# Reordering GpSimd's gathers, adjacency loads and layer-norm steps in a graph attention kernel

## The chip, the cores and the metric

One core of a Trainium2 chip runs the whole program. The metric is the device time of one execution in microseconds; lower is better. A profiled execution gives the span from the first to the last instruction and one row for each instruction.

## The reference

One layer of graph attention with a feed-forward part, for 2048 nodes of 256 features, 8 heads of 32. Cut to what matters:

```python
hs = layer_norm(relu(norm(x)));  ht = layer_norm(h_target)
q = (ht @ Wq + bq) / sqrt(32);  k = hs @ Wk + bk;  v = hs @ Wv + bv      # [2048, 8, 32]
logits = where(adj != 0, q . k, -1e30)                                   # [8, 2048, 2048]
ctx = softmax(logits) @ v
y = layer_norm(ht + ctx @ Wo + bo)
out = x + y + gelu(y @ W1) @ W2
```

The adjacency matrix is sparse and random: a row has a handful of neighbours (the diagonal is always set, the density is 0.2% from each side).

## The kernel before

The kernel computes K and V of all nodes first, stores them to memory as rows of 512 numbers, and then works on 16 tiles of 128 target nodes. For a tile it does not form the 2048 logits of each node; it finds out which neighbours each node has and fetches their K and V rows with indirect DMAs.

**Finding neighbours.** An adjacency tile (128 x 2048) is loaded by GpSimd's queue (`load_adj`, L451) into one of four places. ScalarE squares and counts it (`square`, L651), TensorE packs it into words (`put_in_words`, L1391, two tiles at a time), VectorE splits the words by level (`find_levels`, L944 to L951), sorts out up to 24 keys for each node (`rank_keys`) and turns them into row numbers (`make_index`). A node's first 11 neighbours are its own slots. Neighbours beyond 11 are moved to lanes of a twelfth, shared slot (`share_a`, `take_offsets`, `own_places`, `take_shared`), whose row numbers are `far_index`.

**Gathers.** GpSimd issues one indirect DMA for each slot, twelve for each tile, 128 rows of 2 KB each, into `near`, a ring of 3 tiles (`gather`, L540). Before the gathers of tile n, `free_ring(n)` waits until VectorE has used up tile n-3 (`weighed`) and the row numbers of its pair exist. The gather of the shared slot waits for `far_index`. A load of tile m waits until the words of the tiles that held its place are made (`worded >= m//2 - 1`).

**Rounds.** Five engines run hand-written programs in step; round n is, on VectorE: product of query and K rows of the 11 own slots (`score`, L1101), product for the shared slot (L1105), the reciprocal of tile n-1's sums (L1137), the sum over 32 features (L1112), some shared-slot work of a later pair, the clamp (L1122), and the product of V rows with the exponentials (`weigh`, L1130). In even rounds the layer-norm moments of the two tiles before follow (`measure`, L1142 and L1144) and then a level search for the pair four tiles ahead; in odd rounds a ranking. ScalarE makes the exponentials and copies, TensorE sums the weighted rows (`sum_up`, L1469), applies Wo (L1487, L1490), and works the feed-forward part of an earlier pair (L1513, L1527).

**Layer norm of y.** `root_pair(e)`, four small operations on GpSimd (L482, L485, L488, L491), turns the moments of tiles 2e and 2e+1 into scale and shift. It waits for `measured`, from VectorE's round 2e+2. ScalarE's `norm_pair(e)` (L736) waits for it at the end of that round, and TensorE's `turn_y(e)` for that.

**GpSimd's order.** After the preamble, for tiles 0 and 1: ring wait, twelve gathers; between them one load. Then a loop over pairs: for tile n and for tile n+1, the ring wait, eleven gathers, a load of tile n+5 or n+6, the shared slot's gather; then `root_pair` for the pair before. All of these stand in one queue in program order. SyncE's queue carries the x rows of the last addition and the output, and is not touched.

Of the kernel before, what the change touches and what calls it, by code (L numbers as in the profile page):

```python
# [30 lines left out]
SLOTS = 11  # L31
# [9 lines left out]
def graph_attention(nc, x, adj, nodemask, h_target, ln1_scale, ln1_bias, Wq, bq, Wk, bk, Wv, bv, Wo, bo,  # L41
# [4 lines left out]
    ST = S // P  # L46
# [18 lines left out]
    with ExitStack() as ctx:  # L65
# [287 lines left out]
        def pair_in(n, first):  # L353
            e = (n - first) // 2
            return e if (n - first) % 2 == 0 and 0 <= e < NP else None
# [13 lines left out]
        def normed_in(n):  # L369
            return pair_in(n, 2)  # L370
# [8 lines left out]
            return pair_in(n, 6)  # L379

        FIRST_SQUARES = 5
        FIRST_ADJ = 5

        @block.sync
        def _(sp):
# [61 lines left out]
        def _(pool):  # L447
            def load_adj(m):
                if m >= TILES:
                    pool.wait_ge(worded, m // 2 - 1)  # L450
                pool.dma_start(adjacency[:, m % TILES, :], adj_rows[m]).then_inc(adj_in[m % TILES], 16)  # L451
# [26 lines left out]
            def root_pair(e):  # L478
                pool.wait_ge(measured, MEASURE_STEPS * 2 * (e + 1))
                if e >= 2:  # L480
                    pool.wait_ge(normed_y, 2 * (e - 1))
                nc.gpsimd.tensor_scalar(rstd_y[:, e % 2], moments_y[:, e % 2, :, 1:2], EPS, None, ALU.add  # L482
                                        ).then_inc(rooted_y, 1)
                pool.wait_ge(rooted_y, ROOT_STEPS * e + 1)
                nc.gpsimd.tensor_tensor(rstd_y[:, e % 2], rstd_y[:, e % 2], minus_half[:, 0:2, None], ALU.pow  # L485
                                        ).then_inc(rooted_y, 1)
                pool.wait_ge(rooted_y, ROOT_STEPS * e + 2)
                nc.gpsimd.tensor_tensor(shift_y[:, e % 2], moments_y[:, e % 2, :, 0:1], rstd_y[:, e % 2], ALU.mult  # L488
                                        ).then_inc(rooted_y, 1)
                pool.wait_ge(rooted_y, ROOT_STEPS * e + 3)  # L490
                nc.gpsimd.tensor_scalar(shift_y[:, e % 2], shift_y[:, e % 2], -1.0, None, ALU.mult  # L491
                                        ).then_inc(rooted_y, 1)
# [40 lines left out]
            def gather(n, slots):  # L533
                for s in slots:
                    if s == SLOTS:
                        pool.wait_ge(shared, SHARE_STEPS * (n // 2) + 13)
                        ids = far_index[:, n:n + 1]
                    else:
                        ids = index[:, n, s:s + 1]
                    pool.indirect_dma_start(  # L540
                        out=near[:, n % RING, s, :], out_offset=None, in_=kv_saved,
                        in_offset=bass.IndirectOffsetOnAxis(ap=ids.bitcast(U32), axis=0),
                        bounds_check=S - 1, oob_is_err=False
                    ).then_inc((far_in if s == SLOTS else near_in)[n % RING], 16)

            def free_ring(n):
                if n < RING:
                    for parity in range(2):
                        pool.wait_ge(kv_stored[parity], KV_STORES[parity])
                else:  # L550
                    pool.wait_ge(weighed, n - RING + 1)
                pool.wait_ge(indexed, 2 * (n // 2) + 2)
# [3 lines left out]
            load_adj(TILES + 2)  # L556
            free_ring(1)
            gather(1, range(PLACES))
            for n in range(2, ST + 1, 2):
                for m in (n, n + 1):  # L560
                    if m < ST:
                        free_ring(m)
                        gather(m, range(SLOTS))
                    if m + FIRST_ADJ < ST:
                        load_adj(m + FIRST_ADJ)
                    if m < ST:
                        gather(m, (SLOTS,))
                root_pair(normed_in(n))

            general = load_flag(pool, "pool")  # L570
            with pool.If(general):
# [1100 lines left out]
```

## Time and profile before

| | us |
|---|---|
| median of 3 runs | 382.99 (381.94 to 383.11) |
| the profiled execution | 381.94 |
| its span, first to last instruction | 380.2 |
| TensorE busy | 332.2 (87%) |
| VectorE busy | 301.1 (79%) |
| GpSimd busy | 237.8 (63%) |
| ScalarE busy | 170.2 (45%) |

A busy share counts instructions that run; time in which an engine waits or issues is left out. Matmuls are pipelined, so a busy TensorE is not one at its peak. Of GpSimd's time, the 176 gathers of own slots took 177.7 us at 1010 ns each, with 57.2 us idle in front of them, 54.2 of it put down to "issue", time in which the engine waited for nothing that the profile shows.

### The profile page before, as it was taken

The page shows a single profiled execution, that of the slowest core. Times are in us where ns is not written, and L with a number is a line of the kernel's source. Part 1 is how long each engine was busy: PE and PEld are TensorE (multiplying, and loading weights), DVE is VectorE, ACT ScalarE, POOL GpSimd, SP SyncE. Part 2 cuts the span into 40 slices and gives each one's busy share as a digit, 9 for nine tenths or more (in the row PEclk, how much of TensorE's full clock was granted, in tenths as well). Part 3 has the DMA queues.
Part 4 walks back from the last instruction along what each step waited for, and adds up shares of the span by engine and source line. Part 5 has one row for each costly group of instructions (what it writes and reads, how often), then busy time and mean ns, then how long its engine had stood idle before and what let it go on. Part 6 is the DMA issues. An engine that isn't in the chain of part 4 may idle for free.

```text
span 380.2 us, 5345 instructions
## 1 busy us (share of the span) xinstructions
PE 332.2 (87%) x1654; PEld 276.9 (73%) x1654; DVE 301.1 (79%) x678; ACT 170.2 (45%) x407; POOL 237.8 (63%) x303
## 2 busy tenths in 40 slices
PE   3899997519577599999999998999999999999984
PEld 1588886408466488888887787878788887788874
DVE  5977897398999997899999998998998959562110
ACT  4999856301323347154545623471632525343210
POOL 6664037777778787777777777777777777300100
PEclk9999999956999789999999999999999999999998
DMA  7996969697787766667775876673656547201000
GB/s 232 288 262 244 241 217 294 182 301 209 191 257 182 207 147 193 148 166 191 192 176 145 213 200 178 148 235 100 170 149 180 152 116 218 67 0 55 0 29 32
DMA packets 31158, 65.64 MB, mean 173 GB/s; under 512 B 5370, under 2 KB 15894, under 8 KB 31128
## 3 DMA queue, kind: packets, MB, share of 16 engines
q0 software_dynamic: 17696, 49.27, 49.6%
q1 hardware_dynamic: 13408, 15.99, 12.6%
q8 instruction: 15, 0.25, 0.3%
q14 instruction: 15, 0.12, 0.1%
q10 hardware_dynamic: 24, 0.01, 0.0%
HBM read 76.82 MB, written 6.29 MB: 219 GB/s over the span
## 4 chain that ended last, share of the span: by engine, by line
PE 31%; DVE 29%; POOL 16%; issue 12%; DMA 7%; ACT 2%; POOLq 0%; DVEq 0%; ACTq 0%
POOL near L540 15%; DVE logits L1112 8%; PE turned L1527 8%; DVE near L1101 6%; PE wide L1513 5%; DMA near<-kv_saved,far_index 5%; PE lines L1469 4%; PE lines L1344 4%; PE turned L1345 3%; DVE values L1130 3%; PE small L1391 2%; DVE left L948 1%; DVE top L944 1%; DMA near<-kv_saved,index 1%; DVE result L1153 1%
## 5 line engine op out<-in xcount | busy, mean ns | idle before, releaser
L540 POOL DMA_INDIRECT near<-kv_saved,index x176 | 177.7, 1010 | 57.2 <-issue 54.2
L1469 PE MATMUL lines<-values,ident 128*128 128x264 f32 x352 | 84.6, 398 | 9.4 <-DVE values L1130 7.5
L1469 PEld LDWEIGHTS lines<-values,ident 128*128 128x128 f32 x352 | 67.7, 196 | 23.5 <-issue 12.0
L1101 DVE TENSOR_TENSOR near<-near,lines 128x2816 f32<-128x2816 f32 x16 | 49.3, 3080 | 19.5 <-DMA near<-kv_saved,index 19.5
L1513 PE MATMUL wide<-yT,w 128*128 128x256 f32 x256 | 61.0, 389 | 0.0
L1527 PE MATMUL turned<-w,hidden 128*128 128x256 f32 x256 | 58.5, 382 | 2.6 <-DVE result L1153 2.6
L1130 DVE TENSOR_TENSOR values<-near,small 128x3072 f32<-128x3072 f32 x16 | 53.6, 3351 | 2.5 <-ACT small L716 2.5
L1527 PEld LDWEIGHTS turned<-w,hidden 128*128 128x128 f32 x256 | 47.5, 190 | 10.9 <-DVE result L1153 5.0
L1112 DVE TENSOR_REDUCE logits<-near 128x96 f32<-128x3072 f32 x16 | 53.6, 3347 | 0.0
L1513 PEld LDWEIGHTS wide<-yT,w 128*128 128x128 f32 x256 | 48.8, 195 | 6.4
L729 ACT ACTIVATE context<-lines,sums_inverse 128x32 f32<-128x32 f32 x128 | 24.6, 307 | 43.3 <-DVE sums_inverse L1137 43.3
L651 ACT ACTIVATE adjacency<-adjacency 128x2048 bf16<-128x2048 bf16 x16 | 30.5, 1907 | 0.0
L736 ACT ACTIVATE y<-y,shift_y,rstd_y 128x256 f32<-128x256 f32 x16 | 8.7, 593 | 45.4 <-POOL shift_y L491 45.4
L753 ACT ACTIVATE hidden<-wide 128x512 f32<-128x512 f32 x32 | 19.6, 612 | 19.3 <-PE wide L1513 19.0
L660 ACT COPY lines<-q_rows 128x256 f32<-128x256 f32 x16 | 6.4, 402 | 37.7 <-DVE near L1105 37.7
L1391 PE MATMUL small<-adjacency,powers 128*128 128x256 bf16 x128 | 15.8, 278 | 5.3 <-ACT adjacency L651 5.3
L1344 PE MATMUL lines<-wkv,hsT 128*128 128x256 f32 x64 | 19.3, 384 | 0.9 <-ACT hsT L624 0.9
L540 POOL DMA_INDIRECT near<-kv_saved,far_index x16 | 16.4, 1025 | 4.9 <-issue 4.9
L1345 PE MATMUL turned<-wkv,hsT 128*128 128x256 f32 x64 | 19.0, 379 | 0.0
L1361 PE MATMUL turned<-wq,ht 128*128 128x256 f32 x64 | 15.7, 388 | 3.2 <-ACT ht L643 3.2
L1391 PEld LDWEIGHTS small<-adjacency,powers 128*128 128x128 bf16 x128 | 12.5, 100 | 7.6 <-ACT adjacency L651 6.0
L482 POOL TENSOR_SCALAR rstd_y<-moments_y 128x2 f32<-128x2 f32 x8 | 2.2, 281 | 24.0 <-DVE moments_y L1144 23.5
(148 smaller groups left out, 509.8 us busy)
## 6 DMA issues: line engine op xcount, KB each, us to landing
adjacency<-in_adj POOLq DMA_DIRECT2D x16, 512.0 KB, 7.8
kv_saved<-kv_out SPq DMA_DIRECT2D x3, 1024.0 KB, 6.5
near<-kv_saved,index POOLq DMA_INDIRECT x176, 3.7
ht<-in_L_gnn_h_target SPq DMA_DIRECT2D x4, 512.0 KB, 18.5
w<-in_L_gnn_W SPq DMA_DIRECT2D x2, 1024.0 KB, 9.3
xr<-in_x SPq DMA_DIRECT2D x8, 256.0 KB, 4.7
out<-result SPq DMA_DIRECT2D x8, 256.0 KB, 3.0
xs<-in_x SPq DMA_DIRECT2D x3, 512.0 KB, 6.4
```

The costliest lines, as they stand in the source:

```text
L540: pool.indirect_dma_start(out=near[:, n % RING, s, :], out_offset=None, in_=kv_saved, in_offset=bass.IndirectOffsetOnAxis(ap=ids.bitcast(U ...
L651: nc.scalar.activation(adjacency[:, m % TILES, :], adjacency[:, m % TILES, :], ACT.Square, accum_out=squares[:, m:m + 1]).then_inc(squared, 1)
L729: nc.scalar.activation(context[:, hs], acc[:, hs], ACT.Copy, scale=sums_inverse[:, n, h:h + 1]).then_inc(divided, 1)
L1101: nc.vector.tensor_tensor(rows, rows, query_ps[:, None, :].to_broadcast([P, SLOTS, D]), ALU.mult).then_inc(scored, 1)
L1112: nc.vector.tensor_reduce(logits[:], near[:, n % RING, :, 0:D].rearrange("p s (h i) -> p s h i", i=HD), AX_X, ALU.add).then_inc(scored, 1)
L1130: nc.vector.tensor_tensor(values[:, :, 0:D].rearrange("p s (h i) -> p s h i", i=HD), near[:, n % RING, :, D:2 * D].rearrange("p s (h i) -> ...
L1344: pe.matmul(lines[:, n % 2, 0:D], rows, wkv[:, d, 0:D], start=(d == 0), stop=(d == DC - 1))
L1345: mm = pe.matmul(turned[:, n % 2, 0:D], rows, wkv[:, d, D:2 * D], start=(d == 0), stop=(d == DC - 1))
L1391: mm = pe.matmul(words, powers[:, b, :], adjacency[:, at:at + 2, b * P:(b + 1) * P], start=(b == 0), stop=(b == ST - 1))
L1469: pe.matmul(acc, ident[:], values[:, s, :], start=(s == 0), stop=False)
L1513: mm = pe.matmul(wide[:, f % 2, half * 2 * P:(half + 1) * 2 * P], w1[:, d, fs], yT[:, e % 2, d, :], start=(d == 0), stop=(d == DC - 1))
L1527: pe.matmul(dst, hidden[:, f, ts], w2[:, f, :], start=(f == 0), stop=False)
```

## The change

The number of tiles by which loads run ahead of gathers (`FIRST_ADJ`) goes from 5 to 7, and GpSimd's loop over pairs has another order. With S(n) for the eleven gathers of tile n, F(n) for its shared slot's gather, A(m) for the load of tile m and R(e) for `root_pair(e)`, the stream behind the gathers of tile 1 was

    S2 A7 F2 S3 A8 F3 R0 | S4 A9 F4 S5 A10 F5 R1 | ... | S14 F14 S15 F15 R6 | R7

and becomes

    A7 S2 A8 | S3 F2 A9 S4 A10 R0 F3 | S5 F4 A11 S6 A12 R1 F5 | ... | S15 F14 R6 F15 | R7

with the same waits ahead of each item. Nothing else is changed.

```diff
-        FIRST_ADJ = 5
+        FIRST_ADJ = 7
...
             gather(1, range(PLACES))
-            for n in range(2, ST + 1, 2):
-                for m in (n, n + 1):
-                    if m < ST:
-                        free_ring(m)
-                        gather(m, range(SLOTS))
-                    if m + FIRST_ADJ < ST:
-                        load_adj(m + FIRST_ADJ)
-                    if m < ST:
-                        gather(m, (SLOTS,))
-                root_pair(normed_in(n))
+            for n in range(0, ST + 1, 2):
+                if 0 < n < ST:
+                    free_ring(n + 1)
+                    gather(n + 1, range(SLOTS))
+                    gather(n, (SLOTS,))
+                if n + FIRST_ADJ < ST:
+                    load_adj(n + FIRST_ADJ)
+                if n + 2 < ST:
+                    free_ring(n + 2)
+                    gather(n + 2, range(SLOTS))
+                if n + 1 + FIRST_ADJ < ST:
+                    load_adj(n + 1 + FIRST_ADJ)
+                e = normed_in(n)
+                if e is not None:
+                    root_pair(e)
+                if 0 < n < ST:
+                    gather(n + 1, (SLOTS,))
```

## Rows read from the trace of the kernel before

**Rows 1.** Page, part 1: busy us (share of the span) xinstructions of each engine.

```profile
PE 332.2 (87%) x1654; PEld 276.9 (73%) x1654; DVE 301.1 (79%) x678; ACT 170.2 (45%) x407; POOL 237.8 (63%) x303
```

**Rows 2.** Waits of GpSimd: what waited <- for what: us in total, times, longest.

```profile
POOL near L540 <- issue: 59.0, 182, 2.8
POOL rstd_y L482 <- DVE moments_y L1144: 23.5, 1, 23.5
...
POOL near L540 <- DVE owner_T L1038: 1.2, 4, 0.3
```

**Rows 3.** Timeline of GpSimd: start us, duration us, instruction, idle before and releaser.

```profile
87.36 1.00 POOL L540 DMA_INDIRECT near<-kv_saved,index  x1 [0.30 <-issue]
...
102.44 1.04 POOL L540 DMA_INDIRECT near<-kv_saved,far_index  x1 [0.30 <-issue]
...
118.73 1.04 POOL L540 DMA_INDIRECT near<-kv_saved,far_index  x1 [0.30 <-issue]
...
122.39 1.24 POOL L540 DMA_INDIRECT near<-kv_saved,index  x1 [0.48 <-issue]
...
157.17 1.15 POOL L540 DMA_INDIRECT near<-kv_saved,index  x1 [0.53 <-issue]
...
323.82 0.99 POOL L540 DMA_INDIRECT near<-kv_saved,index  x1 [0.30 <-issue]
...
325.12 1.00 POOL L540 DMA_INDIRECT near<-kv_saved,far_index  x1 [0.30 <-issue]
```

**Rows 4.** Timeline of VectorE, rounds 2 to 6, 14 and 15.

```profile
109.97 0.42 DVE L1105 TENSOR_TENSOR near<-near,lines 128x256 f32<-128x256 f32 x1
...
119.42 0.18 DVE L1144 BATCH_NORM_AGGREGATE moments_y<-stats_y 128x2 f32<-128x6 f32 x1
...
126.92 0.41 DVE L1105 TENSOR_TENSOR near<-near,lines 128x256 f32<-128x256 f32 x1
...
142.75 0.41 DVE L1105 TENSOR_TENSOR near<-near,lines 128x256 f32<-128x256 f32 x1
...
155.24 0.42 DVE L944 TENSOR_SCALAR top<-small 128x256 int32<-128x256 int32 x1 [0.69 <-PE small L1391]
...
178.06 0.41 DVE L1105 TENSOR_TENSOR near<-near,lines 128x256 f32<-128x256 f32 x1
...
313.80 0.41 DVE L1105 TENSOR_TENSOR near<-near,lines 128x256 f32<-128x256 f32 x1
...
323.40 0.18 DVE L1144 BATCH_NORM_AGGREGATE moments_y<-stats_y 128x2 f32<-128x6 f32 x1
...
327.90 3.09 DVE L1101 TENSOR_TENSOR near<-near,lines 128x2816 f32<-128x2816 f32 x1 [4.32 <-DMA near<-kv_saved,index]
...
330.90 0.41 DVE L1105 TENSOR_TENSOR near<-near,lines 128x256 f32<-128x256 f32 x1
```

**Rows 5.** Waits of VectorE for gathers.

```profile
DVE near L1101 <- DMA near<-kv_saved,index: 19.5, 5, 8.7
...
DVE near L1105 <- DMA near<-kv_saved,far_index: 1.3, 2, 1.0
```

**Rows 6.** Chain that ended last: start us, us, what.

```profile
102.44 7.50 DMA near<-kv_saved,far_index
...
323.82 3.98 DMA near<-kv_saved,index
```

**Rows 7.** All gathers, issue to landing.

```profile
DMA to landing us min/median/max: 2.5/3.7/7.7
```

**Rows 8.** Windows: busy us of each engine, TensorE's granted clock, DMA.

```profile
78.00:84.00 6.00, 0.00 (x0) 0.00 (x0) 5.93 (x10) 0.46 (x2) 4.61 (x5) 0.50 0.85 273
```

**Rows 9.** Timeline of TensorE: sums of tiles 0 and 1, last work of round 1.

```profile
85.24 8.11 PE L1469 MATMUL lines<-values,ident 128*128 128x264 f32 x22 [7.55 <-DVE values L1130]
...
102.46 5.13 PE L1469 MATMUL lines<-values,ident 128*128 128x264 f32 x22 [1.56 <-issue]
...
108.24 1.97 PE L1361 MATMUL turned<-wq,ht 128*128 128x256 f32 x8
```
## The prediction

> **What bounds the kernel now.** Names used: S(n) is the eleven gathers of tile n's own slots, F(n) the gather of its twelfth, shared slot, A(m) an adjacency load, R(e) the four small GpSimd operations behind the layer norm of pair e, and p(n) the moment at which VectorE starts its second product of round n, the one that needs F(n). I read the busy shares first: GpSimd is busy 63% and VectorE 79% [rows 1], which by itself accuses neither. The waits of GpSimd say more: ahead of the gathers it lost 59.0 us in 182 pieces to "issue", about 0.3 us for each gather, and what it waited for VectorE there came in pieces of 0.3 us; its only long wait for the layer norm's moments is a single one of 23.5 us, after the last gather [rows 2]. So from the first gather to the last GpSimd never stands still for a reason: it is a conveyor. One gather takes 1.30 us from start to start (323.82 to 325.12), twelve gathers and a load 16.3 us (102.44 to 118.73), a pair with its two loads and its R 34.8 us (122.39 to 157.17) [rows 3].
>
> VectorE runs in step behind it. Its pair of rounds took 32.8 us at first (109.97 to 142.75) and 35.3 us next (142.75 to 178.06), and ahead of round 15 it sat idle 4.32 us until the gathers had landed [rows 4]; all such waits are 19.5 us in five, the longest, 8.7, being round 0's [rows 5]. The chain of waits says the same at its two ends: F(2) was issued at 102.44 and landed 7.50 later, at 109.94, and p(2) is 109.97; the last gather of S(15) went out at 323.82, landed 3.98 later, and VectorE resumed at 327.90 [rows 4, 6]. Nothing in GpSimd's stream is ahead of VectorE by as much as a tile of gathers.
>
> **What the change does to this conveyor.** No instruction is added or removed. The order per pair was S(n) A F(n) S(n+1) A F(n+1) R, and becomes S(n+1) F(n) A S(n+2) A R F(n+1). Three edits:
>
> 1. F(n) of an even tile moves behind S(n+1): eleven gathers, 11 x 1.30 = 14.3 us later.
> 2. F(n+1) of an odd tile moves behind S(n+2) and behind R, again 14.3 us of gathers plus R. R waits for moments that VectorE makes at the end of round n.
> 3. Loads run two tiles further ahead. Each lengthens the stream by about 0.6 us wherever it stands (16.3 less 12 x 1.30, rounded), and there are as many. A load has a wait of its own, for TensorE's words of the tiles whose place it takes, and with two tiles less distance this one can bite; A(8) and the odd loads ask for words of a round that is long over, A(10), A(12) and A(14) for those of the round that runs. The good side: F(n) no longer stands right behind a load. SyncE's and ScalarE's queues issue what they did.
>
> Start. F(1) ends where it did; A(7) pushes S(2) from 87.36 to 88.0, S(2) ends at 102.3, A(8) makes it 102.9, S(3) ends at 117.2, where F(2) is issued: 14.8 us later than the 102.44 of before [rows 3]. For the landing I take 3.98, the row with no load before it; ends for this cost are the least and the greatest landing of all gathers, 2.5 and 7.7 us [rows 7]. So p(2) = 121.2 instead of 109.97: +11.2. The round's moments were ready 9.6 us after p(2) (119.60) [rows 4], so now 130.8. Meanwhile GpSimd does A(9), S(4), A(10) until about 134.0 and finds the moments ready; R and the step to the next gather take 2.4 us (118.73 to 122.39, less a gather) [rows 3], so F(3) goes out at 136.4 and lands about 5 us later (a load stands 3 us before it, so between 3.98 and 7.50), 141.4. VectorE's level search and its first product would have let it go on at 130.8 + 7.3 = 138.1 (126.92 less 119.60) [rows 4]: a new stall of 3.3 us, and p(3) = 141.4 against 126.92, +14.5.
>
> Middle. From there neither side can catch up or run away: GpSimd's pair is still 34.8 us and VectorE's 33 to 35, nearly all of it work. But GpSimd now meets VectorE. At R of round 2 it has a margin of 3.2 us (134.0 against 130.8); VectorE's next pair, 35.3, is longer than its own 34.8. In round 4 the load comes first: p(4) = 141.4 + 15.8 = 157.2 (142.75 less 126.92), and the level search had TensorE's words at 155.24, 12.5 us after p(4) [rows 4], so now at 169.7. GpSimd stands at A(12) at 168.2 (from F(3), 136.4: S(5), F(4), A(11), S(6), that is 24 gathers and a load, 31.8), waits 1.5 us for the words, and R, whose moments came just before them, follows. In round 6, and for the moments alone in rounds 8 to 14, I take 0 to 0.3 us each: 2 us in total for the stream up to F(14), bounds 0 and 5. Queued behind such a wait are R, F(n+1) and S(n+3); VectorE waits for F(n+1), and so a loop closes: round n, R, F(n+1), round n+1. The ring costs nothing: S(n+2) needs the weighted values of round n-1, which VectorE makes ahead of the moments, within 9.6 us of p(n-1). ScalarE's normalisation waits for R as before, with the next round's query copy, context and exponentials behind it; they are wanted only once p(n+1) is past.
>
> End. Up to F(14) the stream holds all that it held up to F(15) but one gather: 325.12 - 1.30 = 323.8, plus 2.0 of waits = 325.8. The 323.8 is the firm part: no ordering of VectorE can make it earlier. F(14) lands at 329.8 = p(14), against 313.80. Moments 9.8 us later (313.80 to 323.58): 339.6. A tenth of a microsecond and R's 2.4: F(15) goes out at 342.1 and lands at 346.1 = p(15); the first product of round 15 is done by 342.7, so VectorE stalls 3.4 us here, in place of the 4.32 that goes. Before, p(15) was 330.90 [rows 3, 4]: +15.2. Behind p(15) nothing is changed, so the 49.3 us from there to the end of the span stay. Span 380.2 + 15.2 = 395.4; the profiled execution took 381.94, 1.7 more than its span, so 397.1; it was 1.05 below the median of the runs shown, hence 398.2, rounded to 398.
>
> The least: last landings of 2.5 and no waits give p(15) = 323.8 + 2.5 + 9.8 + 2.5 + 2.5 = 341.1, +10.2, a time of 393.2. The most: landings of 7.7 and 5 us of waits, 323.8 + 5 + 7.7 + 9.8 + 2.5 + 7.7 = 356.5, +25.6, 408.6; but the row with no load ahead makes 3.98 far the likelier landing.
>
> On that landing the Trainium skill, DMA: Bandwidth & Descriptors, section "Anatomy of one DMA - SWDGE (gpsimd) path", has a formula of about 2.0 us plus bytes over 436,000 per us. For a gather of 128 rows of 2 KB that makes an estimate of 2.6 us, against the 3.98 of [rows 6]; the sum would then be 2.8 us lower, 395.4. I go by the row.
>
> **Rivals.**
>
> *The odd gather closes a slow loop* (12%). F(3), F(5) and F(7) have a load 3 us ahead of them. If they land as F(2) did, 7.5 us after issue [rows 6], each of these rounds loses 2 to 3 us more, and since VectorE has no slack it keeps them: +6, 404. For it: landing behind a load was slow. Against: the load has a 3 us start now.
>
> *The clock of TensorE* (9%). TensorE's work of round 1 ended at 110.2 [rows 9], and what follows needs p(2), now 121.2: it will stand idle for some 12 us. In a stretch of this kind it had no matmul and a granted clock of 0.50, the 1.2 GHz level [rows 8], and the 22 matmuls of the sum after it took 8.11 us where they take 5.13 at full clock [rows 9]. That is 3.0 us, hidden in round 2, as the sum is wanted only after p(3). If it lasts into the busier rounds 3 and 4 it costs 3 us once or twice: 401 to 404.
>
> *The other side: the gathers come ahead* (3%). With S(n+1) and S(n+2) issued before F and R, the first products find their rows ready, and the four waits after round 0, 19.5 - 8.7 = 10.8 us [rows 5], go: 372. It decides if GpSimd has idle time in front of the gathers that the new order fills. It has none beyond pieces of 0.3 us [rows 2], so the rows come no sooner than the stream allows.
>
> *Hidden anyway* (2%). If VectorE's second product had a tile of slack, nothing is seen: 383. Against it p(2), 0.03 us behind the landing [rows 4, 6].
>
> **How the numbers follow.** The forecast, 398, has 74%, its own range 393.5 to 401.5. The two slower rivals reach 404, which I cut at 403.5; the two others together have 5% and are left out. Range 393.5 to 403.5. A difference of 0.3% is what a measurement of this kernel can tell from none: faster 3%, same 2%, slower 95%.
>
> **What would show it.** In the profile after: VectorE's second product of round 2 starts near 121 and waits some 11 us for the shared gather, where it waited for nothing; VectorE's waits of the second product, 1.3 us in two before [rows 5], grow to 20 us and more, and those of the first product after round 0 nearly vanish; the last shared gather is issued near 342 instead of 325.12, behind an R that had to wait for the moments; GpSimd waits a microsecond or two in front of A(12) and has no long idle time in front of S(n). If F(2) is issued near 117 and p(2) still is near 110, the whole reasoning is wrong. If p(3) is 145 or later, the slow loop is the cause; if VectorE waits for TensorE's sums in rounds 3 to 5, the clock is.

## The result

| | before | after |
|---|---|---|
| median of the timed runs | 382.66 us (381.94 to 383.11, 4 runs) | 394.49 us (394.04 to 395.02, 4 runs) |
| ratio to before, 95% interval | | 1.0311 (1.0289 to 1.0334) |
| the profiled execution | 381.94 us | 395.59 us |
| its span | 380.2 us | 393.9 us |

The changed kernel is 11.8 us slower by the medians and 13.7 us by the two spans. The difference between the two numbers is no part of the change: the profiled execution of before lay 0.7 us below its median, that of after 1.1 us above.

The busy shares (page, part 1: busy us, share of the span, instructions) hardly moved: the same work, spread over a longer time.

```profile
PE 337.4 (86%) x1654; PEld 280.3 (71%) x1654; DVE 300.6 (76%) x678; ACT 170.1 (43%) x407; POOL 238.8 (61%) x303
```

The waits of VectorE after (what waited, for what: us in total, times, longest) answer to [rows 5]. The second product, L1105 before and L1112 now, waited 1.3 us in two; it now waits 26.0 us in eight, half of it in one piece. The first product (L1101 before, L1108 now) keeps only its waits of rounds 0 and 1.

```profile
DVE near L1112 <- DMA near<-kv_saved,far_index: 26.0, 8, 12.8
...
DVE near L1108 <- DMA near<-kv_saved,index: 10.3, 2, 9.2
...
DVE sums_inverse L1144 <- PE lines L1478: 6.0, 1, 6.0
```

The timeline of VectorE after (start us, duration, instruction, idle before and what ended it), rounds 2 and 3 and the last products, answers to [rows 4].

```profile
122.93 0.42 DVE L1112 TENSOR_TENSOR near<-near,lines 128x256 f32<-128x256 f32 x1 [12.84 <-DMA near<-kv_saved,far_index]
...
132.34 0.18 DVE L1151 BATCH_NORM_AGGREGATE moments_y<-stats_y 128x2 f32<-128x6 f32 x1
...
140.87 0.42 DVE L1112 TENSOR_TENSOR near<-near,lines 128x256 f32<-128x256 f32 x1 [0.94 <-DMA near<-kv_saved,far_index]
...
312.91 0.42 DVE L1112 TENSOR_TENSOR near<-near,lines 128x256 f32<-128x256 f32 x1 [3.98 <-DMA near<-kv_saved,far_index]
...
328.09 0.42 DVE L1112 TENSOR_TENSOR near<-near,lines 128x256 f32<-128x256 f32 x1 [3.11 <-DMA near<-kv_saved,far_index]
...
343.81 0.42 DVE L1112 TENSOR_TENSOR near<-near,lines 128x256 f32<-128x256 f32 x1 [2.47 <-DMA near<-kv_saved,far_index]
```

And GpSimd's timeline after, to be read against [rows 3]: F(2) goes out at 117.90 instead of 102.44, F(3) at 137.20 instead of 118.73 behind S(4), a load and R(0). The stream then runs in its new order with one short wait, 0.57 us ahead of a load, until R(6), where GpSimd stands 12.07 us for the moments of round 14 with F(15) behind it.

```profile
117.90 1.00 POOL L540 DMA_INDIRECT near<-kv_saved,far_index  x1 [0.30 <-issue]
118.90 0.60 POOL L451 DMA_DIRECT2D adjacency<-in_adj  x1
...
134.16 0.60 POOL L451 DMA_DIRECT2D adjacency<-in_adj  x1
134.84 0.33 POOL L482 TENSOR_SCALAR rstd_y<-moments_y 128x2 f32<-128x2 f32 x1
...
137.20 1.17 POOL L540 DMA_INDIRECT near<-kv_saved,far_index  x1 [0.47 <-issue]
...
325.39 0.99 POOL L540 DMA_INDIRECT near<-kv_saved,far_index  x1 [0.30 <-issue]
338.45 0.23 POOL L482 TENSOR_SCALAR rstd_y<-moments_y 128x2 f32<-128x2 f32 x1 [12.07 <-DVE moments_y L1151]
...
340.55 1.14 POOL L540 DMA_INDIRECT near<-kv_saved,far_index  x1 [0.47 <-issue]
```

**Where the 13.7 us are.** Cut the span at p(3) and at p(12), the starts of the second product in rounds 3 and 12. Every number of this table comes from the timeline of VectorE and the span of the kernel named; the last column is the median of the timed runs.

| kernel | p(3) | p(3) to p(12) | p(12) to the end | span | median |
|---|---|---|---|---|---|
| before | 126.9 | 154.6 | 98.7 | 380.2 | 382.66 |
| after | 140.9 | 154.7 | 98.3 | 393.9 | 394.49 |
| loads_only | 128.1 | 157.5 | 99.0 | 384.6 | 386.24 |
| start_prompt | 140.2 | 154.1 | 98.8 | 393.0 | 394.67 |
| odd_prompt | 139.3 | 155.2 | 98.1 | 392.5 | 393.85 |
| last_pair | 140.9 | 153.9 | 97.4 | 392.2 | 393.43 |
| dose5 | 134.4 | 155.3 | 96.3 | 386.0 | 387.56 |
| light_r | 127.0 | 151.7 | 96.3 | 375.0 | 376.89 |
| light_r2 | 127.3 | 151.7 | 95.9 | 374.9 | 377.34 |
| light_r_after | 140.1 | 151.8 | 96.2 | 388.2 | 389.83 |

Between before and after the first column takes 14.0 us, the middle 0.1 and the end -0.4. The whole loss is there by round 3 and is then only carried. How far a single trace can be trusted here is shown by after_cut, below, which is the same code as the changed kernel up to round 13: its p(12) is 294.15, that of the changed kernel 295.60. A difference of 1.5 us in a column can be chance.

### The profile page after: what moved, and what is told of

The parts are those of the page before. It is cut to its first block, busy times and chain, and to the rows that moved or that the text cites. A ratio compares the mean times of both kernels' runs of the same rounds, so it can differ in the third digit from the quotient of the medians.

```text
span 393.9 us, 5345 instructions
## 1 busy us (share of the span) xinstructions
PE 337.4 (86%) x1654; PEld 280.3 (71%) x1654; DVE 300.6 (76%) x678; ACT 170.1 (43%) x407; POOL 238.8 (61%) x303
## 2 busy tenths in 40 slices
DMA packets 31158, 65.64 MB, mean 167 GB/s; under 512 B 5370, under 2 KB 15894, under 8 KB 31128
## 4 chain that ended last, share of the span: by engine, by line
POOL 28%; PE 28%; DVE 22%; issue 13%; DMA 6%; ACT 1%; POOLq 1%; DVEq 0%; ACTq 0%
POOL near L540 25%; DVE logits L1119 7%; PE turned L1534 6%; DMA near<-kv_saved,far_index 5%; PE wide L1520 5%; PE lines L1476 4%; PE lines L1351 3%; PE turned L1352 3%; DVE near L1108 2%; PE small L1398 1%; POOL rstd_y L485 1%; PE wide L1325 1%; PE turned L1497 1%; DVE stats L862 1%; DVE values L1137 1%
## 5 line engine op out<-in xcount | busy, mean ns | idle before, releaser
L1476 PE MATMUL lines<-values,ident 128*128 128x264 f32 x352 | 86.0, 403 | 9.2 <-DVE values L1137 8.1
L1476 PEld LDWEIGHTS lines<-values,ident 128*128 128x128 f32 x352 | 68.8, 199 | 23.5 <-issue 11.6
L1108 DVE TENSOR_TENSOR near<-near,lines 128x2816 f32<-128x2816 f32 x16 | 49.3, 3079 | 10.3 <-DMA near<-kv_saved,index 10.3
L1112 DVE TENSOR_TENSOR near<-near,lines 128x256 f32<-128x256 f32 x16 | 6.7, 417 | 26.0 <-DMA near<-kv_saved,far_index 26.0
L482 POOL TENSOR_SCALAR rstd_y<-moments_y 128x2 f32<-128x2 f32 x8 | 2.2, 270 | 35.3 <-DVE moments_y L1151 34.9
L540 POOL DMA_INDIRECT near<-kv_saved,far_index x16 | 17.4, 1086 | 5.9 <-issue 5.9
L1398 PE MATMUL small<-adjacency,powers 128*128 128x256 bf16 x128 | 17.7, 298 | 3.7 <-ACT adjacency L658 3.7
L1488 PE MATMUL turned<-ident,context 128*128 128x128 f32 x32 | 7.0, 303 | 15.7 <-ACT context L736 15.7
```

Of the source, the lines that this page charges most:

```text
L540: pool.indirect_dma_start(out=near[:, n % RING, s, :], out_offset=None, in_=kv_saved, in_offset=bass.IndirectOffsetOnAxis(ap=ids.bitcast(U ...
L1108: nc.vector.tensor_tensor(rows, rows, query_ps[:, None, :].to_broadcast([P, SLOTS, D]), ALU.mult).then_inc(scored, 1)
L1398: mm = pe.matmul(words, powers[:, b, :], adjacency[:, at:at + 2, b * P:(b + 1) * P], start=(b == 0), stop=(b == ST - 1))
L1476: pe.matmul(acc, ident[:], values[:, s, :], start=(s == 0), stop=False)
```

## The experiments

The theory at the outset: the shared gathers stand behind a tile of other gathers, VectorE is thereby held one tile of gathers later, and no later part of the kernel has room to give that back. Rivals: the loads that run further ahead, the late R, and the idle spell of TensorE with its low clock.

**loads_only.** The loads as in the change, gathers and R as before.

```diff
-        FIRST_ADJ = 5
+        FIRST_ADJ = 7
...
+            load_adj(7)
+            free_ring(2)
+            gather(2, range(SLOTS))
+            load_adj(8)
+            gather(2, (SLOTS,))
             for n in range(2, ST + 1, 2):
                 for m in (n, n + 1):
-                    if m < ST:
+                    if 2 < m < ST:
...
```

> Only the loads of the change: they run 7 tiles ahead, every gather and every R stands where it stood in the kernel before. If the lateness of the shared gathers is the cause (my theory), this is within 1 us of before, 382 to 384: as many loads in the stream, A(7) and A(8) earlier by one tile each delay S(2) and S(3) by 0.6 us each, which the later part of the stream gives back. If loads that run further ahead are the cause (rival: more DMA traffic beside the first gathers, waits for TensorE's words at A(10), A(12), A(14)), it comes near the changed kernel, 390 or more.

Measured: 386.24 us, ratio 1.0101 (1.0066 to 1.0136), its seven runs between 384.93 and 389.13. Neither number that was expected. The waits of GpSimd in this kernel say why:

```profile
POOL adjacency L451 <- PE small L1396: 4.0, 3, 2.7
```

In the old order the loads of tiles 10, 12 and 14 stand in front of gathers that are on time, and they wait for TensorE's words, 4.0 us in three, with the gathers behind them. F(15) goes out at 330.02 instead of 325.12. In the changed kernel the words are nearly always there, and the same wait is 0.6 us in one. So the waits that cost 3.5 us here are not what costs the changed kernel 11.8 us. What the earlier loads cost beside the new order of the gathers is not shown: no run has that order with the old loads.

**start_prompt.** The first shared gather on time, all others late.

```diff
                 if 0 < n < ST:
                     free_ring(n + 1)
                     gather(n + 1, range(SLOTS))
-                    gather(n, (SLOTS,))
+                    if n > 2:
+                        gather(n, (SLOTS,))
...
-                    gather(n + 2, range(SLOTS))
+                    gather(n + 2, range(SLOTS if n else PLACES))
```

> The changed kernel, but F(2) stands right behind S(2) again; all other shared gathers stay late. Theory: the second product of round 2 starts near 110 instead of 122.93, the wait of 12.84 us goes, but F(3) still goes out behind S(4) and R(0), near 137, so round 3's second product waits instead, some 13 us, and starts at 140 to 141 as before. Total within 1 us of the changed kernel, 394. TensorE's low clock around 114 to 132 us moves or goes; if that clock or the first stall itself is what costs (rival), the time falls by most of the 11.8 us, to 384 to 388.

Measured: 394.67 us, ratio 1.0300 (1.0266 to 1.0334), the changed kernel's time. The wait moved by one round and kept its size, as its timeline shows:

```profile
109.86 0.41 DVE L1113 TENSOR_TENSOR near<-near,lines 128x256 f32<-128x256 f32 x1
...
140.16 0.42 DVE L1113 TENSOR_TENSOR near<-near,lines 128x256 f32<-128x256 f32 x1 [13.16 <-DMA near<-kv_saved,far_index]
```

The late F(3) is enough for the whole loss without the late F(2); odd_prompt, next, shows the reverse. So the first stall is not the price; the place in GpSimd's stream at which VectorE is held is. The low clock of TensorE is not ruled out by this run, as it moved with the stall: the granted clock was 0.50 from 132 to 144 us, where the changed kernel had it from 120 to 126.

**odd_prompt.** F(n+1) moves back in front of S(n+2) and R, right behind F(n).

```diff
                     gather(n + 1, range(SLOTS))
                     gather(n, (SLOTS,))
+                    gather(n + 1, (SLOTS,))
...
                     root_pair(e)
-                if 0 < n < ST:
-                    gather(n + 1, (SLOTS,))
```

> The changed kernel, but F(n+1) of odd tiles stands right behind F(n), so only R stays behind S(n+2). Theory: the waits of the odd rounds (0.94, 0.60, 1.54, 0.51, 3.98 and 2.47 us in the profile of the changed kernel) go, but round 2's wait stays and F(14) is still issued near 326, so its round's second product is near 328 to 329; F(15) is right behind it, and the last round gains about 2.5 us. 391 to 393. If the loop from round n over R and F(n+1) to round n+1 is what costs in each pair (rival), all that these waits sum to, 10 us, is gained: 384 to 386.

Measured: 393.85 us, ratio 1.0282 (1.0247 to 1.0317). The loop rival falls: the waits of the odd rounds are gone (of the four that are left, 17.2 us, the last is round 14's) and the time hardly moves. But that time is also 0.9 us above the range that I gave. The last second product starts at 340.11, 3.7 us earlier than in the changed kernel, and the end comes only 1.4 us earlier, of which 1.2 are there at p(12) already (294.41 against 295.60).

**last_pair.** The last two shared gathers moved forward.

```diff
+                    early = 6 if n == ST - 2 else SLOTS
-                    gather(n + 1, range(SLOTS))
+                    gather(n + 1, range(early))
                     gather(n, (SLOTS,))
+                    gather(n + 1, range(early, PLACES if n == ST - 2 else SLOTS))
...
-                if 0 < n < ST:
+                if 0 < n < ST - 2:
                     gather(n + 1, (SLOTS,))
```

> The changed kernel, but in the last pair F(14) stands behind six gathers of S(15), F(15) right behind S(15), and R(6) last. Theory: the time is lost by VectorE running one tile of gathers behind and is paid at the end, so this gives back what the end allows: the second product of round 14 near 326 (13 us after that of round 13, 312.91), of round 15 near 339 instead of 343.81: 389 to 391. It stays above the kernel before, since rounds 2 to 13 are some 14 us late. Rival, the time is lost in the middle by stalls of TensorE and ScalarE: no gain, 394.

Measured: 393.43 us, ratio 1.0271 (1.0238 to 1.0304), 2.4 us above the range expected. Again the gathers did what was asked, and the end did not follow: p(15) is 340.46, 3.35 us earlier, the span 1.7 us shorter. Of the 1.7, 0.8 are there at p(12) (294.83), ahead of the edit, and the edit has at most 0.9. Its VectorE timeline shows who is late now. In place of the shared gathers it waits for the sums of TensorE:

```profile
326.89 0.21 DVE L1146 RECIPROCAL sums_inverse<-lines 128x8 f32<-128x8 f32 x1 [2.39 <-PE lines L1480]
...
342.20 0.21 DVE L1146 RECIPROCAL sums_inverse<-lines 128x8 f32<-128x8 f32 x1 [1.32 <-PE lines L1480]
...
356.86 0.21 DVE L1146 RECIPROCAL sums_inverse<-lines 128x8 f32<-128x8 f32 x1 [7.26 <-PE lines L1480]
```

That sent me back to the chain of waits of the changed kernel (start us, us, what). From the landing of F(13) it goes through VectorE and ScalarE into TensorE at 318.94 and stays there until 361.30; F(14) and F(15) are not on it, although VectorE waits 3.11 and 2.47 us for them.

```profile
309.60 3.29 DMA near<-kv_saved,far_index
...
318.94 0.71 PE turned L1494 x4
319.65 0.87 PE turned L1497 x4
320.52 1.73 PE wide L1520 x8
322.24 4.96 PE lines L1476 x22
327.21 0.45 PE lines L1478 x2
327.65 3.45 PE wide L1520 x16
...
337.38 5.13 PE lines L1476 x22
...
352.28 4.89 PE lines L1476 x22
```

The windows of the changed kernel say it in one line (the stretch, its length, busy us of PE, PEld, DVE, ACT and POOL, the granted clock, the share of the DMA engines and GB/s): TensorE is busy in 39.42 of 40 us. In the kernel before, the same stretch 14 us earlier has 38.41 of 40, and its chain enters TensorE only at 335.71, behind the last gather of S(15):

```profile
318.00:358.00 40.00, 39.42 (x191) 33.46 (x190) 27.08 (x26) 15.95 (x44) 9.08 (x12) 1.00 0.17 50
...
304.00:344.00 40.00, 38.41 (x182) 31.75 (x181) 25.14 (x19) 14.54 (x40) 18.37 (x21) 1.00 0.34 96
```

The new theory for the end: in the changed kernel, from round 13 on, TensorE sets the pace whatever GpSimd does. Two pairs of kernels test it.

**after_cut and last_pair_cut.** Both leave out the same 32 matmuls of the feed-forward part, once in the changed kernel and once in last_pair; their outputs are not the layer's.

```diff
-                        for d in range(DC):
+                        depth = 1 if e in (NP - 3, NP - 2) else DC
+                        for d in range(depth):
...
```

> Leaves out half of the first feed-forward product of pairs 5 and 6 (16 of 32 matmuls each, 3.5 us of TensorE in round 13 and 3.5 in round 15). Alone it serves as the reference for the next run: if TensorE is the chain from round 13 to the end, it falls by 3 to 5 us, to 389.5 to 391.5, and then the late F(14) and F(15) bound again, so not by all 7.

> The kernel with F(14) and F(15) early (last_pair), with the same matmuls left out. With all matmuls the early gathers gained 1.1 us, though the second product of round 15 came 3.4 us earlier. If TensorE hid the rest (theory), the gain over after_cut is now 2.5 to 4 us: 386 to 388.5. If not (rival: the late R, or the tail by itself), the gain stays near 1 us.

Measured: after_cut 391.85 us, ratio 1.0245 (1.0228 to 1.0262); last_pair_cut 389.83 us, ratio 1.0186 (1.0163 to 1.0210). Some 7 us less of TensorE work shortens the changed kernel by 2.6 us, a little less than expected, so TensorE is on the chain but not alone; and the gain of the early gathers grows from 1.1 to 2.0 us. Behind p(12) the same is seen: 95.9 us in after_cut against 98.3, 93.8 in last_pair_cut against 97.4. The direction is the new theory's, the size is not all there: I had asked for 2.5 us at least. The growth of 0.9 us is small, too, beside the 1.6 us over which the four runs of last_pair_cut spread. In last_pair_cut VectorE still waits for TensorE's sums, 9.6 us in three, so the cut did not free it. TensorE hides part of what the early gathers gain; whether all of it, these runs leave open.

**dose5.** The changed order with five gathers ahead of each shared gather in place of eleven.

```diff
+        FIRST = 5
...
-                    gather(n + 1, range(SLOTS))
+                    gather(n + 1, range(FIRST))
                     gather(n, (SLOTS,))
+                    gather(n + 1, range(FIRST, SLOTS))
...
-                    gather(n + 2, range(SLOTS))
+                    gather(n + 2, range(FIRST))
...
                 if 0 < n < ST:
                     gather(n + 1, (SLOTS,))
+                if n + 2 < ST:
+                    gather(n + 2, range(FIRST, SLOTS))
```

> The changed kernel with a smaller dose: F(n) stands behind five gathers of S(n+1) instead of eleven, and R(n/2-1) and F(n+1) behind five gathers of S(n+2), the other six following. Theory: the lateness that VectorE carries is the number of gathers put ahead of F, so p(2) is about 4 to 5 us later than before (five gathers are 6.5 us, of which the landing of F(2) no longer behind a load gives back 2 to 3), and the total is 386 to 389, against 382.7 and 394.5. If the new places of R and of the loads cost and not the dose (rival), it stays at 393 to 395.

Measured: 387.56 us, ratio 1.0129 (1.0110 to 1.0148): 4.9 us lost against 11.8, with 5/11 of the dose. Its stalls in rounds 2 and 3:

```profile
113.42 0.42 DVE L1116 TENSOR_TENSOR near<-near,lines 128x256 f32<-128x256 f32 x1 [3.09 <-DMA near<-kv_saved,far_index]
...
134.41 0.42 DVE L1116 TENSOR_TENSOR near<-near,lines 128x256 f32<-128x256 f32 x1 [3.99 <-DMA near<-kv_saved,far_index]
```

The rival with 393 to 395 us falls: the loss follows the number of gathers ahead, not the new places of loads and R as such. It is one dose only, and the trace does not follow it evenly: by the table it had lost 7.5 us at p(3) and got 2.4 back after p(12); why its end is shorter than that of before I did not find out. How the 4.9 us divide between gathers, loads and R is not shown either; its loads waited 2.4 us in two for TensorE's words. No run has only a late R.

**far_full.** All lanes of the shared slot fetch a row, in the changed kernel.

```diff
-                first = e * 2 < RING
+                first = True
                 nc.vector.tensor_scalar(far_index[:, ts], far_index[:, ts], -FIRST_KEY, 0 if first else None, ALU.add,
```

> The changed kernel, but lanes of the shared slot without a neighbour fetch row 0 instead of being left out by the bounds check, in all pairs (their weight is zero either way). It asks why the shared gathers of rounds 14 and 15 landed in 2.70 and 3.26 us where I took 3.98. If the few rows that they move are the reason, F(14) now lands after 3.7 to 4.2 us and the time is 1 to 2.5 us longer; if the landing does not depend on the rows moved, nothing changes.

Measured, in a single run: 396.80 us with a span of 395.1, against 395.59 and 393.9 of the changed kernel's profiled execution. F(14), issued at 325.44, let the second product start at 329.02, 3.58 us later, where it was 2.70; F(15) took 3.57 (341.01 to 344.58) where it was 3.26. The landing is just below what was expected. The time is at its lower edge, but one run can't tell 1.2 us from chance. The trace shows how many lanes had fetched nothing: the kernel moved 67.48 MB instead of 65.64, which is 898 rows of 2 KB in twelve shared gathers (those of tiles 0 to 3 fetch in all lanes in every kernel here), 75 of 128 lanes in each. By the adjacency matrix of the reference, which gives the same 898, F(14) fetches 32 rows and F(15) 54. Between these two traces the empty lanes are worth 0.9 and 0.3 us of landing.

**light_r.** Where GpSimd's stream paces the kernel before, a lighter R should help. It does not pace all of it: the chain of before runs through the gathers up to F(2), again from 201 to 231 and from 236 to 247 us, and from 303 to 328, and through VectorE and TensorE in between. GpSimd keeps only the power; VectorE and ScalarE take the rest.

```diff
             def root_pair(e):
...
-                nc.gpsimd.tensor_scalar(rstd_y[:, e % 2], moments_y[:, e % 2, :, 1:2], EPS, None, ALU.add
-                nc.gpsimd.tensor_tensor(rstd_y[:, e % 2], rstd_y[:, e % 2], minus_half[:, 0:2, None], ALU.pow
+                nc.gpsimd.tensor_tensor(rstd_y[:, e % 2], spread_y[:, e % 2], minus_half[:, 0:2, None], ALU.pow
-                nc.gpsimd.tensor_tensor(shift_y[:, e % 2], moments_y[:, e % 2, :, 0:1], rstd_y[:, e % 2], ALU.mult
-                nc.gpsimd.tensor_scalar(shift_y[:, e % 2], shift_y[:, e % 2], -1.0, None, ALU.mult
...
             def norm_pair(e):
+                    nc.scalar.activation(shift_y[:, e % 2, t, :], minus_mean[:, e % 2, t, :], ACT.Copy,
+                                         scale=rstd_y[:, e % 2, t, :]).then_inc(shifted_y, 1)
...
             def measure(e):
+                nc.vector.tensor_scalar(spread_y[:, e % 2], moments_y[:, e % 2, :, 1:2], EPS, None, ALU.add
+                nc.vector.tensor_scalar(minus_mean[:, e % 2], moments_y[:, e % 2, :, 0:1], -1.0, None, ALU.mult
...
```

> The kernel before with a lighter R: GpSimd keeps only the power, VectorE makes the sum with eps and the negated mean (two operations of about 0.1 us), ScalarE the shift (two small activations). GpSimd's stream gets shorter by about 1.3 us in each of the pairs before F(15), some 8 us. Theory (the stream of gathers sets the pace): VectorE's waits of 10.5 us in rounds 13 to 15 shrink and the time falls by 3 to 6 us, to 377 to 380; not by all 8, as VectorE's own work then bounds. Rival, VectorE's and TensorE's own work bounds already: no gain or 1 to 2 us lost for the added work.

Measured: 376.89 us, ratio 0.9852 (0.9822 to 0.9881): 6.0 us faster than before, at the better edge of what was expected, and with light_r2 the fastest kernel of this study. From F(3) to the next tile's first gather it takes 2.04 us, where it took 3.66 (118.73 to 122.39, [rows 3]):

```profile
118.68 1.04 POOL L534 DMA_INDIRECT near<-kv_saved,far_index  x1 [0.30 <-issue]
119.80 0.72 POOL L485 TENSOR_TENSOR rstd_y<-spread_y,minus_half 128x2 f32<-128x2 f32 x1
120.72 1.08 POOL L534 DMA_INDIRECT near<-kv_saved,index  x1 [0.19 <-issue]
```

Of the first product's waits after round 0, 10.8 us in before, 6.0 are left; p(12) comes 2.9 us earlier and the end after it is 2.4 us shorter. Its chain of waits holds no gather behind 90 us, and from 283.80 to 343.10 nothing but TensorE:

```profile
283.80 3.72 PE turned L1531 x16
287.52 0.45 PE turned L1533 x4
...
288.23 5.13 PE lines L1473 x22
...
339.42 3.45 PE wide L1517 x16
```

**light_r_after.** The same edit in the changed kernel.

> The changed kernel with the same lighter R. Theory: up to F(14) the stream is 6 to 8 us shorter, but VectorE, already behind, is bound by its own rounds in the middle, and only the waits of rounds 12 to 15 (about 10 us) can shrink: 388 to 391. If the lateness were a matter of GpSimd's total alone, it would fall by 8 us or more, to 386 or less.

Measured: 389.83 us, ratio 1.0198 (1.0152 to 1.0244). By the table it gains 2.9 us in the middle and 2.1 at the end, what light_r gained in the old order, and its p(3) stays at 140.1. So the loss of the reorder and the gain of the lighter R add up, as nearly as these runs can tell: 12.9 us lie between the two kernels with the lighter R, 11.8 between the two without.

**light_r2.** The lighter R behind two more gathers.

```diff
+                        early = 2 if m == n and n > 2 else 0
...
+                            gather(m, range(early))
+                            root_pair(normed_in(n - 2))
...
+                        gather(m, range(early, SLOTS))
...
+                if n + 2 >= ST:
                     root_pair(normed_in(n))
```

> The lighter R in the order of the kernel before, with R moved behind the first two gathers of S(n+2). In light_r GpSimd stood 3.2 us in three waits for moments at R. Two gathers ahead of R fill these; against it, R comes up to 1.5 us later where it did not wait, and ScalarE and TensorE need it. Theory: within 1 us of light_r (376.9), since from the moments of round 12 to the end TensorE is busy without a gap; if GpSimd's stream still set the pace, 2 to 3 us faster, 374 to 375.

Measured: 377.34 us, ratio 0.9877 (0.9839 to 0.9914), the same as light_r. The waits of VectorE changed hands: those of the first product after round 1 are gone, those for TensorE's sums are there instead.

```profile
DVE sums_inverse L1142 <- PE lines L1482: 11.7, 4, 7.3
DVE near L1106 <- DMA near<-kv_saved,index: 10.1, 2, 8.8
```

In light_r they were 7.2 us in two and 14.5 us in five. Two more gathers ahead of time bought nothing: p(14) came 2.6 us earlier than in light_r (307.00 against 309.62) and the end did not. That agrees with light_r's chain, in which TensorE is next. It is no proof by itself, since R also goes out later here, and ScalarE and TensorE wait for it.

## Why the prediction held, and where it did not

*GpSimd's stream as a conveyor.* Right. F(2) went out at 117.90 (117.2 forecast), F(3) at 137.20 (136.4), F(14) at 325.39 (325.8). About half a microsecond of these is a later first gather in this execution: F(0) at 70.19 instead of 69.69. That F(14) came so near is partly luck: of the 2.0 us of waits that I had put in, 0.57 happened; the late start and another half microsecond lost in small pieces made up for most of the rest.

*The start.* Right: a stall of 12.84 us in round 2 (11.2 forecast), p(2) at 122.93 (121.2), p(3) at 140.87 (141.4). The landing of F(2) was undersized, 5.03 instead of 3.98, that of F(3) oversized, 3.67 instead of 5.

*The middle.* Right that neither side catches up: 154.7 us against 154.6. Most of it is the work of VectorE and its partners: with the lighter R the middle still takes 151.7 and 151.8, so GpSimd's stream holds it up by only 3 us. The wait of A(12) for its words did not happen; A(14)'s was 0.57 us. GpSimd did not wait for moments before round 14 (two waits in all, 34.9 us, of which 22.8 behind the last gather and 12.07 at R(6)). I had put 2.0 us on these waits.

*The end.* The number was near, the reason was wrong. I had p(15) at 346.1 from two landings of 3.98 us and the rest of the span as a constant 49.3. The landings were 2.70 and 3.26, and p(15) was 343.81. far_full shows that their empty lanes are part of it, but only part: the gather from which I had the 3.98 fetched 49 rows, by the adjacency matrix, hardly fewer than F(15). The step that failed is the constant behind p(15), and with it the path of the end. It was 50.1, and where p(15) came earlier it grew: 52.4 in odd_prompt, 51.7 in last_pair. The chain leaves the gathers with F(13), at 312.91, and TensorE holds it from 318.94 to 361.30, so the stalls of rounds 14 and 15, to which I gave the last step of the sum, are mostly hidden. What carries the loss to the end is that p(12) is 14.1 us late. The sum came near because the landings were too long by 2.0 us together and the constant too short by 0.8, which partly cancel. odd_prompt and last_pair, written on the old reasoning, both promised more than they gave.

*From the span to the median.* I added 1.7 and 1.05 us to go from the span of 395.4 to a median of 398.2. In the new runs these steps are +1.7 and -1.1: 393.9, 395.59, 394.49. Of the 3.7 us by which the forecast is above the median, 2.2 come from this step and 1.5 from the span. One profiled execution is not a fixed distance from the median. As a change, 15.2 us were forecast and 11.8 measured.

*The rivals.* The slow loop: F(3) landed 3.67 us after its issue, not 7.5, and odd_prompt removed the loop at little gain. TensorE's clock: it did fall, the windows of the changed kernel (columns as above) show 0.50, its level of 1.2 GHz, after a stretch without a matmul. But the waits of VectorE hold a single one for TensorE's sums, 6.0 us in the last round, where it was 5.7 before, and the chain has no TensorE in it between 101 and 198 us. The low clock is off the chain.

```profile
114.00:120.00 6.00, 0.00 (x0) 0.00 (x0) 0.00 (x0) 0.00 (x0) 4.78 (x6) 0.79 0.60 189
120.00:126.00 6.00, 0.90 (x3) 0.79 (x4) 3.07 (x3) 1.99 (x10) 4.78 (x5) 0.50 0.96 229
```

The other side, gathers that come ahead: the waits of the first product did nearly vanish, 19.5 us in five to 10.3 in two, and the second product's grew by more than twice what went, 1.3 to 26.0.

*The landing by a formula.* The formula of the Trainium skill, DMA: Bandwidth & Descriptors, section "Anatomy of one DMA - SWDGE (gpsimd) path", gave 2.6 us as an estimate for a gather. The traces don't bear it out for one that fetches a row in each lane: 3.57 and 3.58 us in far_full. F(14), with 2.70, lies close to it, but it fetched 32 rows, a quarter of the bytes that the estimate was made for.

## What to carry to other kernels

In a queue that never waits, moving one item back delays it by all that now stands ahead of it, and its user by that less the slack it had. Here F(2) had none, F(3) went out 18.5 us later and held its round 14.0 us later, and moving a whole tile ahead gave nothing in return: nothing could be started sooner. Ask first whether the queue has idle time to fill; if it has none, shorten its items (here 6.0 us by taking three small operations out of it) instead of reordering them. And when the stalls at the end look like the price, check the chain for an engine without gaps behind them: in odd_prompt the last second product came 3.7 us earlier and the end 1.4.

## What the runs showed of the hardware

Indirect gathers of up to 128 rows of 2 KB that follow each other on GpSimd start 1.30 us apart, the median of some 174 in each trace here (1.31 in the three with the lighter R; single ones up to 1.6, one 2.6). GpSimd's part of F(14) is 0.99 us both with 32 rows, in the changed kernel, and with 128, in far_full.

The landing depends on what the gather carries and on what is near. F(14) took 2.70 us with 32 rows and 3.58 with all. F(2), in all lanes, took 7.50 us before, right behind a load [rows 6], 5.03 in the changed kernel, with a load right behind it, and 3.52 in dose5, with no load less than 8 us before or behind it.
